# A sequence layer with experts on one core: a reordered ending, a reordered lead-in, and the scan's end states kept by transfers

### Which function is being tuned?

```python
xn = layernorm(x) * norm_w + norm_b
xi, z = split(xn @ in_proj_w.T)                  # 512 channels each
xc = silu(causal_conv4(xi) + conv_b)
xp = xc @ x_proj_w.T                             # 1 + 16 + 16 columns: dt, B, C
delta = softplus(xp[0] * dt_w + dt_b)
h[t] = exp(delta * A) * h[t-1] + delta * B * xc  # for each channel and each of 16 states
y = sum_n(h * C) + xc * D_skip
x1 = layernorm(2 * x + (y * silu(z)) @ out_proj_w.T)
gates = softmax(x1 @ router_w + router_b); the two best experts of each token, 640 places for each expert
ffn = sum over the chosen experts of gate * (gelu(x1 @ w1 + b1) @ w2 + b2)
out = layernorm(x1 + ffn)
```

### What was edited?

- In the ending, GpSimd gathers the seventh expert's rows from `y_rows` before that expert's own rows are added there; VectorE adds these in SBUF (`mid_stats`) beside the addition in DRAM. The gather of the eighth expert's rows goes behind the rstd of the seventh's. VectorE does three of the eight statistics of all rows before it takes the second half of the last expert's transposed rows, and then alternates the others with the weighing of the seventh's rows. The eighth's bias goes into the gathered rows (`bias_rows`), and its product is read from PSUM directly.
- In the lead-in, section 0 is loaded in four transfers with a semaphore each, and its norm is done tile by tile on VectorE with ScalarE's rstd; the input weights come behind it on the sync engine's queue, the norm and convolution weights on ScalarE's. TensorE's filler transposes go from 50 to 36, and VectorE takes half of the transposed norm.
- The end states of the scans are copied to `carry` by transfers that the sync engine issues, four semaphores in turn, instead of by ScalarE. The ring `h` has 12 places instead of 8, the ring `ch` 4 pairs instead of 6.
- About half of the entries of `PLAN` and `LAST_PLAN` are moved by one or a few steps.

```diff
 RD, LEAD = 8, 6
-RH = 8
-RC = 6
+RH = 12
+RC = 4
+RK = 4
 RB = 2
 LAG = 6
 HALF_SEC = SEC // 2
...
 PLAN = {
...
-    "rstd1": [19], "norm": [20, 21, 22, 24], "silu": [26], "gate_exps": [32], "take_xp": [40],
+    "rstd1": [14], "norm": [19, 20, 20, 24], "silu": [26], "gate_exps": [32], "take_xp": [39],
...
-    "choose": [18, 18, 18, 19], "place": [21, 21], "residual": [22, 23, 27, 31], "choose_b": [51, 52, 52, 54],
+    "choose": [18, 18, 18, 19], "place": [21, 21], "residual": [23, 23, 28, 31], "choose_b": [51, 52, 55, 58],
...
 UNIT = {name: n for n, name in enumerate(ORDER)}
 
 
+def is_saved(n):
+
+    return (n // NST) % PERB != PERB - 1
+
+
 def saved(n):
 
-    return sum(1 for m in range(n + 1) if (m // NST) % PERB != PERB - 1)
+    return sum(1 for m in range(n % RK, n + 1, RK) if is_saved(m))
 
 
...
                 sp.wait_ge(dt_stored, 16 * f)
                 sp.dma_start(soft[:, DG - 1, 0:SEC], dt_rows[f, :].partition_broadcast(P)).then_inc(dt_in, 16)
 
+            def save_carry(n):
+
+                if is_saved(n):
+                    sp.wait_ge(scans, DG * (n + 1))
+                    first = DG * n % RH
+                    with nc.allow_non_contiguous_dma(reason="one number per scan"):
+                        sp.dma_start(carry[:, n % NST, :], h[:, first:first + DG, SEC - 1]).then_inc(carry_done[n % RK], 16)
...
 
-            load_x(0)
-            sp.dma_start(nw_sb[:, :], norm_w).then_inc(norm_in, 16)
-            sp.dma_start(nb_sb[:, :], norm_b).then_inc(norm_in, 16)
-            sp.dma_start(cw_sb[:, :, :], conv_w.rearrange("(g p) o j -> p g (o j)", p=P)).then_inc(conv_in, 16)
+            for i in range(QT):
+                sp.dma_start(x_in[:, i, :], x_v[0, :, i, :]).then_inc(first_x_in[i], 16)
+            sp.dma_start(in_sb[:, :, :], in_w.rearrange("(k p) n -> p k n", p=P)).then_inc(in_proj_in, 16)
             sp.dma_start(cb_sb[:, :], conv_b).then_inc(small_in, 16)
...
+                    save_carry(NST * c + 2 * j)
+                    save_carry(NST * c + 2 * j + 1)
                     if 8 * c + RB + j < ALL // 8:
                         load_c(8 * c + RB + j)
...
             pool.sem_inc(landed, 1)
             pool.wait_ge(gidx_done, LATE + 1)
-            for s in range(FT + 2):
+            pool.wait_ge(mid_zeroed, 2)
+            gather(LATE, ym, mid_in)
+            for s in range(4):
                 all_rstd(s)
             for s in yt_in:
                 pool.wait_ge(s, 16)
-            add_rows(LATE, 0)
-            all_rstd(6)
-            add_rows(LATE, 1)
-            all_rstd(7)
-            for t in range(2, ST):
+            pool.wait_ge(mid_in, 16 * ST)
+            for t in range(ST):
                 add_rows(LATE, t)
-
-
-            pool.wait_ge(added, 16 * ST * (LATE + 1) + 16)
-            pool.wait_ge(mid_zeroed, 2)
-            gather(LATE, ym, mid_in)
-            pool.wait_ge(yg_zeroed, 1)
-            pool.wait_ge(gidx_done, EXPERTS)
-            gather(LATE + 1, yg, yg_in)
+                if t < 3:
+                    all_rstd(t + 4)
+                if t == 2:
+                    all_rstd(7)
+
+
             pool.wait_ge(mmv_done, ST)
             pool.tensor_scalar(mveps[:, :], mmv[:, :, 1], EPS, None, ALU.add).then_inc(mveps_done, 1)
             pool.wait_ge(mveps_done, 1)
             pool.tensor_tensor(mrstd[:, :], mveps[:, :], mhalf5[:, :], ALU.pow).then_inc(mrstd_done, 1)
+            pool.wait_ge(added, 16 * ST * (LATE + 1) + 16)
+            pool.wait_ge(yg_zeroed, 1)
+            pool.wait_ge(gidx_done, EXPERTS)
+            gather(LATE + 1, yg, yg_in)
             pool.wait_ge(out_stored, 16 * (NT // FT))
             for t in range(ST):
...
 
-            def save_carry(n):
-
-                if (n // NST) % PERB != PERB - 1:
-                    act.wait_ge(scans, DG * (n + 1))
-                    first = DG * n % RH
-                    act.activation(carry[:, n % NST, :], h[:, first:first + DG, SEC - 1], ACT.Copy)\
-                        .then_inc(carry_done, 1)
-
             def front_rstd(s):
...
                 act.activation(gexp[:, :, :], gd[:, :, :], ACT.Exp).then_inc(gexp_done, 1)
 
             act.preload_act_table_set("natural_log_exp_and_others")
-            act.dma_start(in_sb[:, :, :], in_w.rearrange("(k p) n -> p k n", p=P)).then_inc(in_proj_in, 16)
+            act.dma_start(nw_sb[:, :], norm_w).then_inc(norm_in, 16)
+            act.dma_start(nb_sb[:, :], norm_b).then_inc(norm_in, 16)
+            act.dma_start(cw_sb[:, :, :], conv_w.rearrange("(g p) o j -> p g (o j)", p=P)).then_inc(conv_in, 16)
             act.wait_ge(zeros_made, 4)
             take_halo(0)
-            front_rstd(0)
             for i in range(QT):
-                normalise(0, i)
+                act.wait_ge(mv1_done, i + 1)
+                act.activation(veps[:, i:i + 1], mv[:, i, 1:2], ACT.Ln, bias=eps[:, 0:1]).then_inc(veps1_done, 1)
+                act.wait_ge(veps1_done, i + 1)
+                act.activation(rstd[:, i:i + 1], veps[:, i:i + 1], ACT.Exp, scale=-0.5).then_inc(rstd1_done, 1)
             act.wait_ge(norm_in, 32)
-            for k in range(KD):
-                take_xnT(0, k)
+            take_xnT(0, 0)
             act.preload_act_table_set("silu_and_others")
             for g in FIRST_GROUPS[:3]:
...
                         make_uT(n + 1, QT - 1)
-                    if n and k % DG == 2:
-                        save_carry(n - 1)
                     if r >= 0:
...
                           start=False, stop=True, skip_group_check=True).then_inc(filled, 1)
 
             pe.wait_ge(masks_made, 8)
-            keep_warm(u_ps[1], 50)
+            keep_warm(u_ps[1], 36)
...
                 dve.wait_ge(u_done, k + 1)
-                if g == 0 and n >= 2:
-                    least(dve, carry_done, SAVED[n - 2])
+                if g == 0 and n >= RH // DG:
+                    least(dve, carry_done[(n - RH // DG) % RK], 16 * SAVED[n - RH // DG])
                 if k % 2 == 0:
...
             dve.memset(empty_row[:, 0:ROW - 1], 0.0).then_inc(empty_made, 1)
             dve.memset(empty_row[:, ROW - 1:ROW], FAR).then_inc(empty_made, 1)
+            front_stats(0, 0)
+            front_mean(0, 0)
             for i in range(QT):
-                front_stats(0, i)
-            for i in range(QT):
-                front_mean(0, i)
+                if i + 1 < QT:
+                    front_stats(0, i + 1)
+                    front_mean(0, i + 1)
+                dve.wait_ge(mv1_done, i + 1)
+                dve.wait_ge(rstd1_done, i + 1)
+                dve.tensor_scalar(x_in[:, i, :], x_in[:, i, :], mv[:, i, 0:1], rstd[:, i:i + 1],
+                                  ALU.subtract, ALU.mult).then_inc(xn_done, 1)
             dve.wait_ge(masks_made, 8)
             dve.wait_ge(conv_in, 16)
             for g in range(DG):
                 for j in range(HALO):
                     dve.tensor_scalar(conv_diag[:, g, j, :], ident[:, :], cw_sb[:, g, j:j + 1], None, ALU.mult)\
                         .then_inc(consts_made, 1)
+                if g == 0:
+                    wait_filled(dve, "xnT", 0, 1)
+                    dve.wait_ge(norm_in, 32)
+                    dve.tensor_scalar(xnT[:, 1, :], bank_of("xnT", 0, 1), nw_sb[:, 1:2], nb_sb[:, 1:2],
+                                      ALU.mult, ALU.add).then_inc(emptied_by("xnT", 0, 1), 1)
             dve.wait_ge(small_in, 16 * 5)
...
                 place(LAST, stage)
 
-            def take_gathered(e):
-                if e:
+            def take_gathered(e, only=None):
+                if e and only != 1:
                     dve.wait_ge(xg_in[e % 2], 16 * ((e + 1) // 2))
                     dve.wait_ge(landed, e)
                     dve.tensor_copy(gidx[:, e % 2, :], xg[:, e % 2, :, ROW - 1]).then_inc(gidx_done, 1)
                 for kd in range(KD if e else 1):
+                    if only not in (None, kd):
+                        continue
                     dve.wait_ge(xgT_psum, KD * e + kd + 1)
...
                 dve.scalar_tensor_tensor(out=nmr[:, now], in0=fmv[:, now, 0], scalar=-1.0, in1=frstd[:, now],
                                          op0=ALU.mult, op1=ALU.mult).then_inc(fnmr_done, 1)
 
+            def bias_rows(t):
+
+                dve.scalar_tensor_tensor(out=yg[:, t, :], in0=b2_bc[:, EXPERTS - 1, :],
+                                         scalar=xg[:, (EXPERTS - 1) % 2, t, DIM:DIM + 1], in1=yg[:, t, :],
+                                         op0=ALU.mult, op1=ALU.add).then_inc(yg_biased, 1)
+
             def late_stats(t):
 
-                add_bias(EXPERTS - 1, t)
-                dve.wait_ge(yg_in, 16 * ST)
-                dve.scalar_tensor_tensor(out=yl[:, t, :], in0=eo[:, t, :], scalar=xg[:, (EXPERTS - 1) % 2, t, DIM:DIM + 1],
-                                         in1=yg[:, t, :], op0=ALU.mult, op1=ALU.add).then_inc(yl_done, 1)
-                dve.wait_ge(yl_done, t + 1)
```

(104 more changed lines are left out.)

### What did one profiled run look like?

One profiled execution on the slowest core, in us unless ns is written; L12 is line 12 of the kernel. 1 busy time (PEld: TensorE's weight loads), 2 busy tenths in 40 slices (PEclk: granted clock), 3 DMA queues, 4 the chain that ended last, 5 costly groups with the idle time before them and its releaser, 6 DMA issues.

```text
span 1290.0 us, 20484 instructions
## 1 busy us (share of the span) xinstructions
PE 1170.5 (91%) x7518; PEld 1003.4 (78%) x7518; DVE 883.3 (68%) x1272; ACT 936.1 (73%) x1597; POOL 876.8 (68%) x574
## 2 busy tenths in 40 slices
PE   8988898889979889997988899788889999999995
PEld 6777797788869778976977797678778888887774
DVE  4796798879888988988898888988861111111333
ACT  5899999999899989989998988999921111111350
POOL 1497877877897799889779978998953222211265
PEclk9998999999989999999999999999999999999988
DMA  3143120131213012111211210133302432333761
GB/s 87 51 147 111 45 70 34 42 94 39 67 42 95 40 65 84 51 51 44 83 43 64 69 34 37 48 116 117 105 26 82 106 81 53 71 102 102 233 163 53
DMA packets 62561, 98.19 MB, mean 76 GB/s; under 512 B 9751, under 2 KB 47788, under 8 KB 62334
## 3 DMA queue, kind: packets, MB, share of 16 engines
q1 hardware_dynamic: 51406, 79.13, 18.9%
q0 software_dynamic: 10512, 16.44, 5.6%
q10 hardware_dynamic: 544, 1.31, 0.3%
HBM read 74.13 MB, written 28.30 MB: 79 GB/s over the span
## 4 chain that ended last, share of the span: by engine, by line
PE 56%; ACT 19%; DVE 9%; POOL 6%; issue 6%; DMA 2%; POOLq 0%; DVEq 0%; ACTq 0%; SPq 0%
PE banks L1149 11%; PE banks L1474 9%; PE banks L1486 9%; PE banks L1160 8%; DVE h L1501 7%; ACT decay L827 6%; ACT uT L844 5%; PE banks L1193 4%; PE banks L1263 3%; POOL ch L651 2%; PE banks L1207 2%; PE banks L1172 2%; PE banks L1217 2%; ACT delta L936 1%; ACT xi L941 1%
## 5 line engine op out<-in xcount | busy, mean ns | idle before, releaser
L651 POOL TENSOR_TENSOR ch<-h,c_bc 128x1024 f32<-128x1024 f32 x255 | 601.9, 2374 | 106.8 <-DVE h L1501 91.9
L1501 DVE TENSOR_TENSOR_SCAN h<-decay,carry,banks 128x512 f32<-128x512 f32 x384 | 473.9, 1264 | 71.5 <-PE banks L1149 41.3
L1149 PE MATMUL banks<-ident,uT 128*128 128x128 f32 x2048 | 326.9, 284 | 73.3 <-DVE h L1501 31.1
L827 ACT ACTIVATE decay<-delta,nega 128x512 f32<-128x512 f32 x512 | 359.4, 713 | 30.4 <-DVE h L1501 27.9
L1149 PEld LDWEIGHTS banks<-ident,uT 128*128 128x128 f32 x2048 | 245.6, 145 | 138.0 <-DVE h L1501 70.5
L1160 PE MATMUL banks<-ident,ch 128*128 128x128 f32 x2048 | 313.1, 279 | 1.7 <-POOL ch L651 1.7
L1160 PEld LDWEIGHTS banks<-ident,ch 128*128 128x128 f32 x2048 | 248.1, 145 | 2.4 <-POOL ch L651 2.4
L1122 ACT ACTIVATE hid<-banks,b_sb 128x640 f32<-128x640 f32 x64 | 50.8, 793 | 203.2 <-PE banks L1474 203.2
L1501 DVE TENSOR_TENSOR_SCAN h<-decay,banks 128x512 f32<-128x512 f32 x128 | 150.5, 1206 | 33.0 <-PE banks L1149 28.7
L741 POOL DMA_INDIRECT y_rows<-eo_w,gidx x35 | 54.4, 1553 | 173.6 <-DVE eo_w L1820 163.7
L844 ACT ACTIVATE uT<-dxT_odd,bcT 128x512 f32<-128x512 f32 x232 | 158.5, 710 | 0.0
(11 more groups left out here) (198 smaller groups left out, 1548.5 us busy)
## 6 DMA issues: line engine op xcount, KB each, us to landing
c_bc<-c_rows SPq DMA_DIRECT2D x64, 512.0 KB, 3.8
w_even<-in_w_dram SPq DMA_DIRECT2D x8, 1024.0 KB, 7.0
w_odd<-in_w_dram SPq DMA_DIRECT2D x8, 1024.0 KB, 7.3
slot_rows<-rows POOLq DMA_DIRECT2D x1, 5160.0 KB, 26.1
xg<-slot_rows SPq DMA_DIRECT2D x7, 645.0 KB, 4.2
x_in<-in_x_dram SPq DMA_DIRECT2D x8, 512.0 KB, 6.5
xb<-in_x_dram SPq DMA_DIRECT2D x8, 512.0 KB, 7.9
y_rows<-rows SPq DMA_DIRECT2D x8, 512.0 KB, 6.3
```

What stands on the lines that cost most here:

```text
L651: pool.tensor_tensor(ch[:, j % RC, :, :], h[:, k % RH:k % RH + 2, :], c_bc[:, q % RB, n % 2:n % 2 + 1, :].to_broadcast([P, 2, SEC]), ALU.m ...
L827: act.activation(decay[:, k % RD, :], delta[:, c % 2, g, :], ACT.Exp, scale=nega[:, n % NST, g:g + 1]).then_inc(decay_done, 1)
L1149: mm = pe.transpose(u_ps[k % 2][:, tcol(i)], uT[:, n % 2, i, g * P:(g + 1) * P], ident[:, :])
L1501: dve.tensor_tensor_scan(h[:, k % RH, :], decay[:, k % RD, :], u_ps[k % 2], start, ALU.mult, ALU.add).then_inc(scans, 1)
```

### What were the times without the change?

| | |
|---|---|
| time, median of 3 runs (lowest to highest) | 1290.04 us (1289.3 to 1292.7) |
| profiled execution: its own time, its span | 1291.73 us, 1290.0 us |
| busy in the span: TensorE, ScalarE, VectorE, GpSimd | 1170.5, 936.1, 883.3, 876.8 us |
| mean granted TensorE clock, of full speed | 0.97 |
| chain of work that ended last: TensorE, ScalarE, VectorE, GpSimd, issue | 56%, 19%, 9%, 6%, 6% |

### What did the forecast say?

Three stretches with own limits: GpSimd's indirect transfers and VectorE in the ending, the input's landing in the lead-in, scans waiting mostly for TensorE in the sections. Gains of 9, 4 and 3 us sum to 16: 1274 us, 8 in 10 between 1262 and 1285.

### Faster or slower?

Run time stayed within half a per cent, down by 0.32%.

The changed kernel takes 1287.02 us (median of 20 runs, 1283.21 to 1291.17) against 1290.89 us for the kernel before (20 runs beside them): a ratio of 0.9968, 95% interval 0.9958 to 0.9978. That is faster by some 4 us, where 16 were forecast. The profiled execution has a span of 1286.9 us against 1290.0. One execution of the kernel before, beside a later experiment, took 1381.49 us at a granted clock of 0.837 and is left out of every comparison.

A forecast was written before the change was run, and what follows sets the result against it.

The forecast's parts named there:

- the moved pieces: In the sections: the table entries moved to other steps, counted as even, inside the 3 us gain there.
- The ending, forecast at 9 us: In the ending: TensorE no longer stops for VectorE's statistics and the first gather moves ahead of the additions; 9 us gained.
- The last additions were the limit: In the ending: the last additions land about when they did, and the eighth's gather starts behind them at once.
- The lead-in, forecast at 4 us: Before the first scan: norm by tiles leaves little between the input's last landing and TensorE's norm transposes; about 4 us gained.
- The end states off ScalarE, forecast at 3 us in the sections: In the sections: ScalarE loses 17.5 us of carry copies, but scans wait more for TensorE, whose work stays; 3 us gained.
- The feared stall of 4 us a section: In six state-saving sections: scans wait for single-number transfers issued behind dt's broadcast, 4 us each; part of the slower rival.
- the forecast's slower rival: Sections: transfer stalls of 4 us in each of six, plus 7 us for misplaced pieces, give 1305 us; slower outcome 0.07.

### Why the prediction missed: the moved pieces were counted as even and cost 13 us

The main cause: the entries moved in the two step tables make the kernel slower by 13.4 us. With both tables of before and everything else of the change, the kernel takes 1273.65 us; with the changed tables, 1287.02. That eats most of what the ending and the lead-in bring, and leaves 4 us of gain. A second pair says the same: with the scans' end states copied by ScalarE and the rings of before, the changed tables cost 17.0 us (1293.42 against 1276.44).

- **The ending, forecast at 9 us: right.** The statistics of all rows no longer stand between the seventh expert's products, and its rows are gathered before the additions instead of behind them. From the last transposes of the eighth expert's rows to the end, the trace has 64.3 us instead of 74.5: 10.2 us. The last additions were the limit, as said: the eighth's gather starts 0.8 us behind their landing, 29.5 us into the ending instead of 37.9.
- **The lead-in, forecast at 4 us: right in size, by another limit.** The first scan starts at 45.0 us instead of 48.7, both at a mean granted clock of 0.92 over the first 45 us. The forecast took 13.07 us for the start of the norm's first transposes; the first started at 11.60, and 13.07 was the start of the last ones. It also let them follow the last tile of the input; but the norm is ready at 7.30 us, and TensorE comes to its transposes only behind its 36 filler transposes, at 9.07. So that the size fits is in part luck. Ending and lead-in alone take the kernel from 1291.26 to 1276.44 us.
- **The end states off ScalarE, forecast at 3 us in the sections: not shown under the tables of before.** There, transfers and rings together take the time from 1276.44 to 1273.65 us, but first to last scan stays at 892.7 and 892.8; the two traces differ in the lead-in, which is the same code at a granted clock of 0.92 and 0.96. Under the changed tables they take the time from 1293.42 to 1287.02 us, and first to last scan from 905.4 to 902.1. How much is the transfers and how much the rings was not tried apart. The feared stall of 4 us a section did not come: the transfers land in 2.0 us at the median and in 14.3 at most, and in the trace of the changed kernel no scan waits for one. With the tables of before one scan's wait of 5.61 us ended with such a landing, at a place where the kernel before stops too, for 4.66 us.
- **The moved pieces, counted as even: this step failed.** It put a change of half the table's entries at zero without holding the new steps against the trace; only the forecast's slower rival had 7 us for misplaced pieces. They cost 13.4 us. Some could have been read there: the rstd of the back norm went from step 39 to 37, where the statistics it needs end at step 37, and two scatters went ahead of a product on which the last section's end hangs.

What the moved pieces do, as far as it is shown:

- In the last section's table, scatters at step 60 instead of 61 and 62 stand ahead of GpSimd's last product for y. With these and the entries beside them moved alone, the time from the last scan to the first expert's transposes grows from 39.0 to 41.9 us, as in the changed kernel, where TensorE stands 2.59 us for that product. (The whole time, 1276.40 against 1273.65, agrees but is not clear of the noise.) GpSimd does what stands first in its program, though the scans that the product needs had ended 2.6 us before it started. The Trainium skill, on the page "PSUM — Partial Sum Buffer", section "Engine vs sequencer instructions", calls the queues of ScalarE, VectorE and GpSimd strict FIFO; the trace agrees, with the product starting at 947.41 us, right behind the second scatter, and 0.3 us behind the last scan's end.
- In the table of the first seven sections, the inner one, the entries of two rstd, the norm, its shift and the copy of the x projection make ScalarE wait for inputs that come up to 3.4 us later: 41.6 us of such waits between 100 and 840 us, against 3.6. These five moved alone cost 8.7 us. But putting them back in the changed kernel took the waits away and left the time at 1285.20, and all the other inner entries moved without them cost 10.4 us. The whole inner table costs 8.8. So ScalarE's waits, the most visible change, are not needed for the loss.
- The loss of the inner table stands in steps 24 to 47: over the first seven sections they take 8.8 us more with both tables changed than with both of before, 4.7 more with the other entries alone and 1.6 with the five alone. VectorE is idle there for 25.7 us instead of 17.5.
- Which of the other entries makes these steps longer is open. So is how much of the five's 8.7 us goes with the granted clock: with the five alone it was 0.964 to 0.971, with both tables of before 0.973 to 0.979, but with both tables changed 0.971 to 0.979.

The forecast time itself, 1274 us, is the time of the change without the moved pieces.

### What carries over to other kernels?

A table that places pieces on steps is a change of its own, and can weigh as much as the code beside it: here 13.4 us against the 14.8 that the new ending and lead-in bring. Hold each moved entry against the trace: what it reads, when that is ready on the other engine, and what stands behind it in its engine's order. GpSimd's last product stood behind two scatters that came one and two steps early, and all that hung on it waited. An engine with time to spare can lose one wait and wait elsewhere instead, as ScalarE did here, so that taking away the most visible new wait can bring nothing. What told that was the reverse test: the suspect moved alone, and the rest moved without it.

### What did the runs show of the hardware that was not expected?

- A transfer of 512 single numbers of 4 bytes within SBUF landed in 2.0 us at the median and in 14.3 at most, and 96 of them did not disturb the loads beside them (`c_bc`, 512 KB: 3.8 us to landing, before and after). They raised the packets from 62,561 to 113,297, but the share of the 16 engines that the queue took only from 18.9% to 21.3%.
- VectorE's `delta` takes 0.67 to 2.91 us for one and the same shape. With the tables of before, VectorE's and then GpSimd's timeline around one of the long ones:

```profile
703.82 0.67 DVE L1546 SCALAR_TENSOR_TENSOR delta<-delta,xi 128x512 f32<-128x512 f32 x1
...
705.59 2.83 DVE L1546 SCALAR_TENSOR_TENSOR delta<-delta,xi 128x512 f32<-128x512 f32 x1
```

```profile
705.34 2.53 POOL L642 TENSOR_TENSOR xi<-delta,xc 128x512 f32<-128x512 f32 x2
```

The long one began while GpSimd was in its two multiplications and ended 0.55 us behind the second; the short one ran while GpSimd only issued scatters. The Trainium skill, on the page "SBUF — State Buffer", section "Summary: rules for kernel authors", states that of a VectorE instruction with two inputs in SBUF and a GpSimd instruction that reads SBUF the second to issue waits for the first; this pair agrees, with 2.83 against 0.67 us, though the long one stood behind two multiplications and not only the first.
